# Linear attention and top-2 experts on one core: batch 0 applied and routed before batch 1's sums, its results stored by slot

**Trace summary.** One profiled execution on the slowest core, in us unless ns is written; L12 is line 12 of the kernel. 1 busy time (PEld: TensorE's weight loads), 2 busy tenths in 40 slices (PEclk: granted clock), 3 DMA queues, 4 the chain that ended last, 5 costly groups with the idle time before them and its releaser, 6 DMA issues.

```text
span 847.0 us, 21313 instructions
## 1 busy us (share of the span) xinstructions
PE 704.5 (83%) x7111; PEld 627.4 (74%) x7112; DVE 594.2 (70%) x1832; ACT 389.1 (46%) x679; POOL 444.8 (53%) x408
## 2 busy tenths in 40 slices
PE   5978878888679871489999988899999999999464
PEld 5867766666568750479999987799998989999343
DVE  4464575788986696399655554466689899899375
ACT  1222424533311065155555544455566766766234
POOL 0233454352417777233777777773656576566332
PEclk9987899999889996599999999999999999999779
DMA  9940000220002222322344444443334544352666
GB/s 284 362 155 1 0 1 1 78 61 1 0 7 106 103 101 92 88 87 81 121 136 149 137 138 133 134 142 120 104 110 162 162 150 145 129 167 96 212 223 215
DMA packets 77375, 99.41 MB, mean 117 GB/s; under 512 B 8571, under 2 KB 67085, under 8 KB 77328
## 3 DMA queue, kind: packets, MB, share of 16 engines
q1 hardware_dynamic: 63600, 63.91, 25.0%
q0 software_dynamic: 13728, 34.91, 11.2%
HBM read 53.65 MB, written 48.03 MB: 120 GB/s over the span
## 4 chain that ended last, share of the span: by engine, by line
PE 52%; DVE 17%; POOL 15%; issue 8%; DMA 4%; ACT 3%; SPq 0%; POOLq 0%; DVEq 0%; ACTq 0%
PE PS L722 18%; PE PS L738 17%; POOL x_slots L448 11%; PE PS L612 4%; PE PS L699 3%; PE PS L584 3%; PE PS L598 3%; POOL y_rows L462 2%; PE PS L566 2%; DVE XR L1028 2%; DMA W<-y_rows 1%; PE PS L550 1%; DVE KS L1082 1%; DVE X L1144 1%; DMA y_rows<-Qb,YID 1%
## 5 line engine op out<-in xcount | busy, mean ns | idle before, releaser
L722 PE MATMUL PS<-Qb,W 128*128 128x128 f16 x3408 | 215.4, 220 | 11.7 <-DVE Qb L1428 6.6
L462 POOL DMA_INDIRECT y_rows<-Qb,YID x142 | 147.5, 1039 | 144.9 <-ACT Qb L913 127.9
L738 PE MATMUL PS<-W,Qb 128*128 x1704 | 209.2, 273 | 6.8 <-DVE Qb L1454 6.7
L722 PEld LDWEIGHTS PS<-Qb,W 128*128 x3408 | 196.8, 98 | 15.7 <-issue 12.4
L738 PEld LDWEIGHTS PS<-W,Qb 128*128 128x128 f16 x1704 | 160.3, 98 | 24.5 <-DVE Qb L1454 8.0
L448 POOL DMA_INDIRECT x_slots<-X,IDX x128 | 129.2, 1009 | 58.2 <-issue 38.7
L893 ACT ACTIVATE Qb<-PS 128x512 f32<-128x512 f32 x142 | 84.7, 596 | 127.3 <-PE PS L722 125.3
L1428 DVE COPY Qb<-PS 128x512 f16<-128x512 f16 x142 | 60.0, 422 | 77.9 <-PE PS L699 77.1
L1454 DVE TENSOR_TENSOR Qb<-Qb 128x512 f16<-128x512 f32 x142 | 104.4, 735 | 4.9
L899 ACT ACTIVATE Qb<-Qb 128x512 f32<-128x512 f32 x142 | 89.5, 630 | 4.6
L913 ACT ACTIVATE Qb<-PS,GATE 128x256 f32<-128x256 f32 x142 | 67.2, 473 | 52.3 <-DMA y_rows<-Qb,YID 39.3
(11 more groups left out here) (205 smaller groups left out, 957.3 us busy)
## 6 DMA issues: line engine op xcount, KB each, us to landing
Qb<-x_slots SPq DMA_DIRECT2D x71, 260.0 KB, 3.1
X<-in_L_attn_x_dram SPq DMA_DIRECT2D x16, 512.0 KB, 8.3
KS<-y_rows SPq DMA_DIRECT2D x32, 256.0 KB
W<-y_rows SPq DMA_DIRECT2D x16, 512.0 KB, 5.9
W<-in_L_ffn_w_dram SPq DMA_DIRECT2D x14, 512.0 KB, 9.0
out_dram<-STG SPq DMA_DIRECT2D x8, 512.0 KB, 3.4
out_dram<-KS SPq DMA_DIRECT2D x8, 512.0 KB, 3.3
y_rows<-Qb,YID POOLq DMA_INDIRECT x142
```

What stands on the lines that cost most here:

```text
L462: nc.gpsimd.indirect_dma_start(out=y_rows, out_offset=bass.IndirectOffsetOnAxis(ap=YID[:, j % 16, :], axis=0), in_=YS[:, v, :], in_offset= ...
L722: last = nc.tensor.matmul(PS[:, 2 + v % 4, hc * P:(hc + 1) * P], w1_block(w, c, wp, hc), XTF[:, v % 2, (2 * c + xp) * P:(2 * c + xp + 1) * P],
L738: last = nc.tensor.matmul(PS[:, 6 + v % 2, 0:D], HHL[:, v % 2, hp, c * P:(c + 1) * P], w2_block(w, c, wp), start=(n == 0), stop=(n == 3 * ...
```

**Timings so far.**

| | us |
|---|---|
| median of 3 runs (851.93 to 853.39) | 852.23 |
| profiled execution, its own time | 848.91 |
| its span | 847.0 |
| PE busy | 704.5 (83%) |
| VectorE (DVE) busy | 594.2 (70%) |
| ScalarE (ACT) busy | 389.1 (46%) |
| GpSimd (POOL) busy | 444.8 (53%) |

**Task.**

```
x: (2, 4096, 256); in all eight experts of 256 -> 512 -> 256
q, k, v = split(x @ W_qkv.T);  q, k = relu(q) + 1e-6, relu(k) + 1e-6
kv = einsum('bnd,bne->bde', k, v);  z = 1 / (q . k.sum(1) + 1e-6)
attn = einsum('bnd,bde,bn->bne', q, kv, z) @ W_out.T + b_out
x = layernorm(x + attn)
logits = x @ router_w.T;  top 2 of 8, softmax of the two values
y_e = square(relu(x @ w1[e])) @ w2[e]
x = layernorm(x + sum over the two chosen experts of weight * y_e)
```

**Patch.** Batch 0 is now applied alone between the two batches' sums, in 8 groups, and routed beside the first three groups of batch 1's sums. Batch 1 is applied in 16 pairs beside the expert tiles 0 to 15 and routed beside the tiles 17 to 25. The slots are filled with padding rows by one direct DMA for each batch before the scatters, so the padding scatters fall away. Batch 0's results are stored by slot by SyncE and come back by GpSimd's indirect gathers, the second of which adds; batch 1's results are scattered as before. The sum of the high and low halves of X moves from GpSimd to VectorE. In SBUF the expert stage's buffers no longer overlay Q, and the relu and its square share one buffer. For the first 20 tiles the first product has two PSUM banks instead of four.

```
-        PEEL = 24
-        COUNT_STEP = 8
+        PEEL = 32
+        COUNT_STEP = 21
+        NARROW = 20
...
+        def bank_of(j, v):
+            return 2 + (v % 2 if isinstance(j, int) and j < NARROW else v % 4)
...
# SyncE
+            for b in range(B):
+                sp.dma_start(xs_v[:, b * ST:(b + 1) * ST, :],
+                             PADROW[:, :].rearrange("p (o c) -> p o c", o=1).broadcast_to([P, ST, ROW])).then_inc(s_fill[b], 16)
...
-            sp.wait_ge(s_scat[0], 16 * (2 * NT + E))
-            sp.wait_ge(u_mm, B * NT)
+            sp.wait_ge(s_scat[0], 16 * 2 * NT)
+            sp.wait_ge(kx_mm, B * NG)
...
+            def store_slots(j, v):
+                sp.wait_ge(y_ev, j + 1)
+                sp.dma_start(ys_v[:, ds(j, 1), :].rearrange("p o d -> p (o d)"), YS[v]).then_inc(s_y[v], 16)
...
# GpSimd
+            for g in range(NG):
+                low_part(g)
+            expert_low(E - 1)
...
-            scatter_padding(0)
-            EARLY = 14
-            for j in range(EARLY):
-                scatter_result(j, j % 8)
             pool.wait_ge(r_done, 2)
-            scatter_padding(1)
...
                 for k in range(2):
                     scatter_tile(1, t, k)
-                for k in range(2 if t % 4 == 3 else 1):
-                    scatter_result(j, j % 8)
...
-            for j in range(j, NS):
+            for j in range(ST, NS):
                 scatter_result(j, j % 8)
...
-                    nc.gpsimd.tensor_tensor(YG[:, 0, t, :], YG[:, 0, t, :], YG[:, 1, t, :], ALU.add).then_inc(yg_step, 1)
...
-                    nc.gpsimd.tensor_tensor(YG[:, 1, t, :], XH[:, n, 0:D], XH[:, n, D:2 * D], ALU.add).then_inc(yg_step, 1)
+                if j - ST < 2 * NT:
+                    gather_rows(j - ST)
...
# TensorE
             attention_sums(0)
+            apply_m()
             attention_sums(1)
-            apply_m(1)
-            pe.wait_ge(x2_done, NG)
...
                 if not known or 0 <= s - 1 < NS:
-                    first_product(s - 1, (k - 1) % 8, w1, first=known and s - 1 < 4)
+                    first_product(s - 1, (k - 1) % 8, w1, first=known and s - 1 < 2)
+                if known and s < PAIRS:
+                    apply_pair(s)
...
# ScalarE
             for s in range(PEEL):
                 act_step(s, s % 8)
+                g = s // 2
+                if s % 2 == 1 and 1 <= g <= NG:
+                    norm_high(NG + g - 1)
+                if s % 2 == 1 and g < NG:
+                    norm_sqrt(NG + g)
+                if s % 2 == 0 and 1 <= g <= NG:
+                    norm_x1(NG + g - 1)
...
# VectorE
+            for g in range(NG):
+                residual_group(g)
...
             for s in range(PEEL):
                 dve_step(s, s % 8)
+                if s < PAIRS:
+                    residual_pair(s)
+                if s % 2 == 0 and 4 <= s < 4 + 2 * NG:
+                    low_part(NG + s // 2 - 2)
...
+            def sum_x(g, u, h):
...
+                V.tensor_tensor(SF[u][:, 2 * h:2 * h + 2, :], XH[:, rows, 0:D], XH[:, rows, D:2 * D], ALU.add).then_inc(c_x, 1)
...
-                V.tensor_tensor(SF[u][:, own, :], YG[:, 0, own, :], YG[:, 1, own, :], ALU.add).then_inc(c_sum, 1)
+                V.tensor_tensor(SF[u][:, own, :], SF[u][:, own, :], YG[u][:, own, :], ALU.add).then_inc(c_sum, 1)
```

More of the change, by code:

```diff
@@ L179, in linear_attention_then_top2_experts @@
[L179 to L183, removed]
+        with ExitStack() as sums:
+            XT = sums.enter_context(nc.sbuf_tensor("XT", [P, 2, DC, GT * P], f32r))
+            WKR = sums.enter_context(nc.sbuf_tensor("WKR", [P, 2, DC, DR], f32r))
+            WQT = sums.enter_context(nc.sbuf_tensor("WQT", [P, 2, DC, D], f32r))
@@ new lines, in linear_attention_then_top2_experts @@
+        AFTER = sb("AFTER", [P, 8 * ROW + 4 * H], f32)
+        assert 8 * ROW + 4 * H <= 2 * DC * (GT * P + DR + D)
+        XG = AFTER[:, 0:8 * ROW].rearrange("p (j c) -> p j c", j=8)
+        XGH = XG.bitcast(f16)
+        RL = AFTER[:, 8 * ROW:8 * ROW + 2 * H].rearrange("p (u h) -> p u h", u=2)
+        HHL = AFTER[:, 8 * ROW + 2 * H:8 * ROW + 4 * H].bitcast(f16).rearrange("p (u s h) -> p u s h", u=2, s=2)
+        KSW = KS[:, :, :, :].rearrange("p u t d -> p (u t d)")
+        XTF = KSW[:, 0:2 * DC * P].bitcast(f16).rearrange("p (u s) -> p u s", u=2)
@@ new lines, in linear_attention_then_top2_experts @@
+        YS = [KSW[:, 2 * DC * P + v * D:2 * DC * P + (v + 1) * D] for v in range(4)] + [Qb[:, v * D:(v + 1) * D] for v in range(4)]
+        SCR = 2 * DC * P + 4 * D
+        C6 = KSW[:, SCR:SCR + GT * 6].rearrange("p (t d) -> p t d", t=GT)
+        CV = KSW[:, SCR + GT * 6:SCR + GT * 8].rearrange("p (t d) -> p t d", t=GT)
+        CW = KSW[:, SCR + GT * 8:SCR + GT * 16].rearrange("p (k t) -> p k t", t=GT)
+        YG = [Qb[:, T // 2 + u * GT * D:T // 2 + (u + 1) * GT * D].rearrange("p (t d) -> p t d", t=GT) for u in range(2)]
@@ L205, in linear_attention_then_top2_experts @@
         s_w = [sem(f"s_w{e}") for e in range(E)]
-        s_tail = sem("s_tail")
+        s_fill = [sem(f"s_fill{b}") for b in range(B)]
         const_done, pool_chain, setup_chain = sem("const_done"), sem("pool_chain"), sem("setup_chain")
@@ L222, in linear_attention_then_top2_experts @@
         s_y = [sem(f"s_y{i}") for i in range(8)]
-        s_yg = [sem(f"s_yg{i}") for i in range(2)]
+        s_z = [sem(f"s_z{i}") for i in range(8)]
+        s_yg = [sem(f"s_yg{i}") for i in range(4)]
         s_o = [sem(f"s_o{i}") for i in range(2)]
-        c_sum, c_stat, c_agg, c_var, c_sd, cn_step, c_rs, c_out = (sem(n) for n in (
-            "c_sum", "c_stat", "c_agg", "c_var", "c_sd", "cn_step", "c_rs", "c_out"))
+        c_x, c_sum, c_stat, c_agg, c_var, c_sd, cn_step, c_rs, c_out = (sem(n) for n in (
+            "c_x", "c_sum", "c_stat", "c_agg", "c_var", "c_sd", "cn_step", "c_rs", "c_out"))
         s_yt = [sem(f"s_yt{i}") for i in range(2)]
         s_ot = [sem(f"s_ot{i}") for i in range(2)]
-        yg_step, y_sum, o_mm = sem("yg_step"), sem("y_sum"), sem("o_mm")
+        y_sum, o_mm = sem("y_sum"), sem("o_mm")
         kap_step, b_own, zl_step, xr_done = sem("kap_step"), sem("b_own"), sem("zl_step"), sem("xr_done")
-        pad_rdy, eid_rdy, y_sum0 = sem("pad_rdy"), sem("eid_rdy"), sem("y_sum0")
+        eid_rdy, y_sum0 = sem("eid_rdy"), sem("y_sum0")
         block = ctx.enter_context(nc.Block())
         PAIRS = NT // 2
-        GAPS = 5
         GAP_K2 = 5
[L240 to L249, removed]
+        def bank_of(j, v):
+            return 2 + (v % 2 if isinstance(j, int) and j < NARROW else v % 4)
         def staged_of(e, k):
@@ L306, in _ @@
                 load_x(gi)
[L309 to L312, removed]
-            sp.wait_ge(s_scat[0], 16 * (2 * NT + E))
-            sp.wait_ge(u_mm, B * NT)
+            sp.wait_ge(s_scat[0], 16 * 2 * NT)
+            sp.wait_ge(kx_mm, B * NG)
             def results(n, v):
-                return 16 * len(range(v, n, 8))
+                return 16 * (len(range(v, n, 8)) - len(range(v, ST, 8)))
             def load_pair(q, v, wait=True):
@@ L326, in load_pair, with slots_round @@
                 sp.dma_start(XG[:, 2 * v:2 * v + 2, :], xs_v[:, ds(q * 2, 2), :]).then_inc(s_g[v], 16)
+            def store_slots(j, v):
+                sp.wait_ge(y_ev, j + 1)
+                sp.dma_start(ys_v[:, ds(j, 1), :].rearrange("p o d -> p (o d)"), YS[v]).then_inc(s_y[v], 16)
+            def slots_round(i):
+                for v in range(4):
+                    load_pair(i * 4 + v, v)
+                    for k in range(2):
+                        j = i * 8 + (2 * v + k - 10)
+                        if not isinstance(j, int) or 0 <= j < ST:
+                            store_slots(j, (2 * v + k - 10) % 8)
             for v in range(4):
                 load_pair(v, v, False)
[L330 to L333, removed]
-                load_pair(q, q % 4)
[L335 to L343, removed]
+            slots_round(1)
+            with sp.Fori(2, ST // 8) as i:
+                slots_round(i)
+            for q in range(ST // 8 * 4, OUT_ROUND * 4 + 4):
+                if q == ST // 2:
+                    sp.wait_ge(s_scat[1], 16 * 2 * NT)
+                load_pair(q, q % 4)
+                for j in (2 * q - 10, 2 * q - 9):
+                    if j < ST:
+                        store_slots(j, j % 8)
             def store_rows(g):
@@ L347, in store_rows @@
                 sp.dma_start(of[:, g * GT:(g + 1) * GT, :], SF[g % 2][:, :, :]).then_inc(s_o[g % 2], 16)
[L349 to L357, removed]
             for g in range(1, NG + 1):
@@ L364, in _ @@
                         store_rows(g - 2)
-                    if v in (1, 3) and g < NG:
-                        load_rows(g, v // 2)
             store_rows(NG - 1)
             for v in range(8):
-                sp.wait_ge(s_y[v], results(NS, v))
+                sp.wait_ge(s_z[v], results(NS, v))
             sp.wait_ge(y_mm, NS)
```

(179 more changed lines are left out.)

119 lines of the change are left out of this document (42 added, 77 removed).

**Estimate beforehand.** VectorE was to bound the first 16 tiles, TensorE the later 120 steps: first tile at 293 us, mixed tiles to 394, routing tiles to 432, steps to 784 against 787, tail 60; forecast 847 us, range 829 to 867.

**Outcome.** The kernel now needs 0.51% less time.

| | before | after |
|---|---|---|
| median, 20 runs each (us) | 851.39 | 846.53 |
| range of the runs | 845.66 to 856.14 | 843.47 to 853.65 |
| span of the profiled execution | 847.0 | 844.0 |
| first expert tile's rows copied (us from the start) | 351.35 | 309.77 |
| the same copy for tile 16 | 399.85 | 389.87 |

The ratio after to before is 0.9949, with a 95% interval of 0.9927 to 0.9971: half a per cent faster.

What follows compares the result with a forecast made beforehand.

Steps and rivals of the forecast that it cites:

- The result scatters no longer hold the tiles of 430 to 600 us: After the routing tiles: without waits for scatters sharing GpSimd, the other 120 steps go at TensorE's 2.93 us, 352 us.
- The scatter chain starts the expert tiles: Before the first expert tile: scatters start near 203 us, take the same 85 us without padding, then landing and load.
- The first expert tile comes at about 293 us: Start of expert tiles: batch 0's apply takes 34 us, routing 28 us, then scatters; first tile 57 us earlier.
- The mixed tiles take 6.3 us: First 16 expert tiles: VectorE sets the pace, 6.3 us instead of 3.1; 101 us against 50, ending near 394.
- The nine tiles that have batch 1's routing beside them take 38 us: Expert tiles after the first 16: nine routing tiles at 4.2 us each, ending at 432 us.
- The start gained is given back: First 16 and nine routing tiles: most of the 57 us earlier start is given back, reaching 432 us.
- The tail stays at 60 us: End of the kernel, after the expert steps end at 784 us: the tail of 60 us stays.

**Why the prediction was right in the sum and wrong in two of its steps.**

The main cause of the measured gain of 0.5% is that batch 0's results no longer pass through GpSimd's scatters. With that half of the change alone, on the old order, the kernel took 843.4 us against 851.3 (ratio 0.9909). With the new order alone, its results still scattered, it took 864.1 us (ratio 1.0166). The order by itself gains nothing; with the results stored by slot, the whole change stands at 0.9949, so the order takes perhaps 0.4% back (the two intervals, 0.9883 to 0.9936 and 0.9927 to 0.9971, still overlap a little). What it takes back is within the cost of one detail, the low parts of batch 0 (the low halves of X) on GpSimd: with them on VectorE the changed kernel stands at 0.9874, and its interval, 0.9826 to 0.9922, overlaps that of the storage alone. So no run shows that the order, freed of this detail, costs or gains anything.

Step by step:

- **The result scatters no longer hold the tiles of 430 to 600 us.** Right, and it is the cause. ScalarE's 39.3 us of waits for a scatter to empty a result buffer fell to none, and TensorE did 2.5 tiles more in 170 us. I took this as a pace of 2.93 us for all later tiles, which comes to about 10 us less than the kernel before needed for them; tiles 25 to 70 came 2.96 us apart (3.16 before), and from tile 25 to the last product the kernel gained 9.4 us on the old one.
- **The scatter chain starts the expert tiles.** Right: 64 scatters took from 221.9 to the landing at 306.4 us, 84.5 us, and 85 had been taken from the old kernel.
- **The first expert tile comes at about 293 us.** Wrong by 16 us: the first rows were loaded from 306.4 and copied at 309.8. Two terms were mis-sized. The apply of batch 0 was to take 34 us and took 47 (VectorE from 137.9 to 184.7), with groups 6.33 us apart from the third on. I had read 36 us for the old stage from a window that was cut to its busy part; its groups were 5.67 us apart, and all eight took 42 us. And I took the low parts off VectorE's time because they moved to GpSimd, where six of them each lengthened a VectorE copy by 1.7 us. With the low parts back on VectorE the groups took 5.67 us and the kernel 841.0 us, a ratio to before of 0.9874 (0.9826 to 0.9922) against 0.9949 (0.9927 to 0.9971) for the change as made. The second term is the routing: 37 us passed from the end of the apply to the first scatter, not 28. The last group's means were copied only at 191.4 us, when VectorE had begun on batch 1's sums; from there it was 30.6 us to the first scatter, against 28.5 in the kernel before.
- **The mixed tiles take 6.3 us**, those with a pair's apply of batch 1 beside them. Wrong by 1.3 us a tile: tiles 0 to 15 took 80.1 us (5.01 each), not 101. I had added mean durations of VectorE's instructions, and these overlap: in the timeline one began at 158.56 us and the one ahead of it ended at 158.64, and a mixed tile has 20 of them. Between 318 and 388 us (14 tiles) VectorE's durations add up to 81.2 us, 5.8 a tile, but cover only 66.6 us, 4.8 a tile; so the overlap is 1.0 of the 1.3 us. I had also left out TensorE. With 24 of 32 statistics instructions taken away two tiles in the middle still took 4.72 us each, with TensorE never idle, 1.85 us of it the pair's apply.
- **The nine tiles that have batch 1's routing beside them take 38 us.** Right: 39.2.
- **The start gained is given back.** Right, but by luck more exactly than the two wrong terms deserved: 41.6 us gained at tile 0; the 16 mixed tiles took 31.6 us more than the same tiles before (80.1 against 48.5) and the nine routing tiles 13.8 us more (39.2 against 25.5). The late start and the quicker mixed tiles cancelled to within 3 us at tile 25 (forecast 432, measured 429.1).
- **The tail stays at 60 us.** Nearly: from the start of the last tile's second product to the end it took 60.3 us in the profile before and 62.9 after. It lay between 63.9 and 64.5 in the four other profiles, with either order and either way of storing results, so neither half of the change explains it. The granted clock of this stretch was 0.81 in the profile before, 0.75 after and 0.74 to 0.77 in the others; that this is the cause was not shown.

Why the new order costs so much without the other half is shown too. Batch 1's rows are routed at tile 25, at 433 us, and its 64 scatters (84 us alone) have to be done before tile 70. With 40 result scatters between them they ended at 571 us, and TensorE waited 10.5 us for the first rows of batch 1, then ran at half its clock until 581 us. In the changed kernel the same scatters ended at 516 us, 46 us ahead of tile 70. The storage by slot is what gives the late routing its slack.

The Trainium skill has the rule behind the blocked copy, in "SBUF — State Buffer", section "Who interferes with whom": the port pair that VectorE shares with GpSimd is an exclusive lock, held for the whole instruction, and a copy can need both ports. The trace agrees: the 128x4 copy lasted 1.83 us beside a GpSimd instruction of 2.12 us and ended with it. Beside a later GpSimd instruction (188.17 to 190.32 us) VectorE's instructions that read PSUM kept their 0.17 and 0.41 us, while one with two inputs in SBUF took 1.61 us, against 0.16 us in the kernel with the low parts on VectorE:

```profile
188.73 1.61 DVE L1216 SCALAR_TENSOR_TENSOR KAP<-P 128x8 f32<-128x8 f32 x1
```

**What to carry to other kernels.**

Starting a stage earlier by moving work into it bought nothing here that the runs can show: before the earlier start is counted, sum what each engine then has to do in that stage, TensorE too. Look for the queue that carries two kinds of traffic: 71 result scatters in the queue of the row scatters cost about 8 us here, and direct stores by another queue removed that. And when elementwise work goes from VectorE to GpSimd, look for a small VectorE instruction beside it that it holds up, as the copies of the means were here.

**What the runs showed of the hardware that was not expected.**

- A VectorE copy of 128x4 float32 took 0.16 us alone and 1.83 us beside a GpSimd tensor_tensor of 128x1024 (2.12 us), ending within 0.02 us of it.
- Durations of back-to-back VectorE instructions overlap by about 0.08 us each, so a sum over many small ones overstates a stage: 5.8 us summed for a mixed tile, 4.8 us covered.
- GpSimd's indirect scatters came every 1.27 us for rows of 1,040 bytes and every 1.30 us for results of 1,024 bytes, with nothing to wait for.
